# Preparing the next layer's projection weights, rope and first split during the feed-forward part

### What is the reference?

```python
def attn_layer(x, Wqkv, qs, ksc, Wo):          # x: 8 x 512 x 128, Wqkv: 128 x 3072
    q, k, v = jnp.split(x @ Wqkv, 3, -1)       # 16 heads of 64
    q = l2norm(q) * qs;  k = l2norm(k) * ksc   # one scale vector per layer
    q = q * cos * scale + rotate_half(q) * sin * scale
    k = k * cos / scale + rotate_half(k) * sin / scale
    return local_attention(q, k, v) @ Wo       # windows of 32, each sees itself and the one before

def ffn_layer(x, g, bln, W1, b1, W2, b2):      # W1: 128 x 682, W2: 341 x 128
    hg = (layernorm(x) * g + bln) @ W1 + b1
    a, gate = jnp.split(hg, 2, -1)
    return a * gelu(gate) @ W2 + b2

for i in range(6):
    x = attn_layer(shift_tokens(x), Wqkv[i], q_scale[i], k_scale[i], Wo[i]) + x
    x = ffn_layer(shift_tokens(x), ln_g[i], ln_b[i], W1[i], b1[i], W2[i], b2[i]) + x
```

### What was edited?

The raw projection weights come in three transfers, v first, then k, then q, as soon as the last query and key tiles are turned. ScalarE makes each third's high part after one of the first three groups of Gelu in the feed-forward part of the layer before; GpSimd scales the rope there in the first step, makes the low parts in the second and the first input half's low part in the third. TensorE waits for each third by itself, and for the end of the feed-forward sums only ahead of the first query projection. The feed-forward weights are split in attention slots, the high part on ScalarE in slot (1, 3), the low part on GpSimd in slot (2, 3). For the first layer the load is issued ahead of the memsets, and VectorE makes the low parts. The last layer runs the same preparation with nothing behind it that uses it.

```diff
@@ -950,6 +950,7 @@
         FFW_IN = 16 * (1 + 3 * 3 + 2 + 1)
 
         VS_IN = 16 * 8
+        THIRDS = (2, 1, 0)
 
         def placed(par, w):
 
@@ -957,7 +958,8 @@
 
         made = sem("made")
 
-        raw_in, wout_in, scale_in, ffw_in = sem("raw_in"), sem("wout_in"), sem("scale_in"), sem("ffw_in")
+        raw_in = [sem(f"raw_in_{n}") for n in "qkv"]
+        wout_in, scale_in, ffw_in = sem("wout_in"), sem("scale_in"), sem("ffw_in")
         vs_in = [sem("vs_in0"), sem("vs_in1")]
         out_done = sem("out_done")
 
@@ -1059,9 +1061,15 @@
                 eng.tensor_tensor(xl[rows, cols], half_source(s, half, rows), xh[rows, cols].bitcast(F32),
                                   ALU.subtract).then_inc(xl_made, 1)
 
+        def third(i):
+            return slice(INNER * i, INNER * (i + 1))
+
+        def last_projected(eng, lay):
+
+
+            eng.wait_ge(v_mm, 2 * (lay * (B * TPS) + CREDIT))
+
         def feed_forward(eng, step):
-
-
 
             for i in range(B // 2):
                 step(i, i + 1 if i + 1 < B // 2 else None)
@@ -1069,9 +1077,13 @@
 
         @block.sync
         def _(sp):
+            def load_out(lay):
+                sp.dma_start(w_out[:], Wout[bass.ds(lay, 1), :, :].rearrange("a (j p) d -> p (a j) d", p=P)).then_inc(wout_in, 16)
+
             def load_attention(lay):
-                sp.dma_start(w_raw, Wqkv[bass.ds(lay, 1), :, :].rearrange("a c n -> (a c) n")).then_inc(raw_in, 16)
-                sp.dma_start(w_out[:], Wout[bass.ds(lay, 1), :, :].rearrange("a (j p) d -> p (a j) d", p=P)).then_inc(wout_in, 16)
+                for i in THIRDS:
+                    sp.dma_start(w_raw[:, third(i)],
+                                 Wqkv[bass.ds(lay, 1), :, third(i)].rearrange("a c n -> (a c) n")).then_inc(raw_in[i], 16)
                 for i, v in enumerate((qs, ks)):
                     v = v[bass.ds(lay, 1), :]
                     wide = v.broadcast_to([P, HB])
@@ -1118,13 +1130,20 @@
 
                 attention(sp, lay, slot)
 
+                sp.wait_ge(qt_mm, 2 * (lay * (B * TPS) + B * TPS + CREDIT))
+                sp.wait_ge(kt_mm, 2 * (lay * (B * TPS) + B * TPS + CREDIT))
                 if prefetch:
-
-                    sp.wait_ge(attn_done, lay * (B * TPS) + B * TPS + TPS)
                     load_attention(lay + 1)
-
+                    sp.wait_ge(y_mm, lay * (B * TPS) + B * TPS + CREDIT)
+                    load_out(lay + 1)
+                else:
+                    for i in THIRDS:
+                        sp.sem_inc(raw_in[i], 16)
+                    sp.sem_inc(scale_in, 96)
+
+            load_attention(0)
+            load_out(0)
             sp.wait_ge(made, 6)
-            load_attention(0)
             with sp.Fori(0, LAYERS - 1) as lay:
                 layer(lay, True)
             layer(LAYERS - 1, False)
@@ -1145,15 +1164,16 @@
 
             pool.wait_ge(made, 6)
 
-            def layer(lay):
-
+            def scale_rope(lay):
                 pool.wait_ge(scale_in, 96 * lay + 96)
-                pool.wait_ge(attn_done, lay * (B * TPS) + TPS)
+                pool.wait_ge(rk_made, 2 * (lay * (B * TPS) + CREDIT))
+                pool.wait_ge(rq_made, 2 * (lay * (B * TPS) + CREDIT))
                 for i in range(4):
                     pool.tensor_tensor(rope[:, i, :, :],
                                        rank["const"][:, C_ROPE + i * TPS * HB:C_ROPE + (i + 1) * TPS * HB].rearrange("p (t d) -> p t d", t=TPS),
                                        bc(qk_scale[:, i, :], 1, TPS), ALU.mult).then_inc(rope_made, 1)
 
+            def layer(lay):
                 def slot(lay, s, t, ages):
                     T = number(lay, s, t)
                     mine = t1[:, t % 2, :, :]
@@ -1185,6 +1205,10 @@
                             pool.wait_ge(kn_made, at(T, 0, 1, 1))
                             split_rest(pool, lay, *new)
                             pool.wait_ge(xl_made, 2 * halves(lay, *new) + 2)
+                    if (s, t) == (2, 3):
+                        pool.wait_ge(hi1_made, lay + 1)
+                        pool.tensor_tensor(w1_lo[:], w1_raw[:], w1_hi[:].bitcast(F32), ALU.subtract).then_inc(lo1_made, 1)
+
                 attention(pool, lay, slot)
 
                 def norm(i):
@@ -1196,10 +1220,21 @@
                 def step(old, new):
                     if new is not None:
                         norm(new)
+                    if old == 0:
+                        scale_rope(lay + 1)
+                    if old == 1:
+                        last_projected(pool, lay + 1)
+                        for n, i in enumerate(THIRDS):
+                            pool.wait_ge(hi_made, 3 * (lay + 1) + n + 1)
+                            pool.tensor_tensor(w_lo[:, third(i)], w_raw[:, third(i)], w_hi[:, third(i)].bitcast(F32),
+                                               ALU.subtract).then_inc(lo_made, 1)
+                    if old == 2:
+                        split_rest(pool, lay + 1, 0, 0)
 
                 norm(0)
                 feed_forward(pool, step)
 
+            scale_rope(0)
             with pool.Fori(0, LAYERS) as lay:
                 layer(lay)
 
@@ -1299,16 +1334,21 @@
                     if t % 2 == 0:
                         pe.wait_ge(xl_made, 2 * halves(lay, s, t // 2) + 2)
                     if not score:
-                        pe.wait_ge(lo_made, 3 * lay + 3)
+                        pe.wait_ge(lo_made, 3 * lay + 1)
                     pe.wait_ge(rq_made, at(T, 1, 2, 2))
                     project(2, 0, 7, t, v_mm)
                     if s == 0 and t == 1:
                         pe.wait_ge(rk_made, at(T, 1, 2, 2))
                 pe.wait_ge(attn_done, at(T, 3, 1, 1))
                 if project_new:
+                    if not score:
+                        pe.wait_ge(lo_made, 3 * lay + 2)
                     project(1, 0, 4, t, k_mm)
                     project(1, 1, 5, t, k_mm)
                     pe.wait_ge(v_made, at(T, 1, 2, 2))
+                    if not score:
+                        pe.wait_ge(lo_made, 3 * lay + 3)
+                        pe.wait_ge(ffn_done, lay * B + B)
                     project(0, 0, 6, t, q_mm)
                 if mix:
                     turn_weights(0)
@@ -1426,10 +1466,7 @@
 
             pe.wait_ge(made, 6)
             with pe.Fori(0, LAYERS) as lay:
-
-                pe.wait_ge(ffn_done, lay * B + B)
                 pe.wait_ge(wout_in, 16 * lay + 16)
-
                 attention(pe, lay, slot)
                 feed(lay)
             for s in range(B):
@@ -1462,6 +1499,11 @@
                 cols = slice(N // 2 * half, N // 2 * (half + 1))
                 for rows in (slice(0, 64), slice(64, P)):
                     copy(xh[rows, cols], half_source(s, half, rows)).then_inc(xh_made, 1)
+
+            def high_part(lay, i):
+                act.wait_ge(raw_in[i], 16 * lay + 16)
+                last_projected(act, lay)
+                copy(w_hi[:, third(i)], w_raw[:, third(i)]).then_inc(hi_made, 1)
 
             def slot(lay, s, t, ages):
                 T = number(lay, s, t)
@@ -1539,6 +1581,9 @@
                     new = next_half(s, t)
                     if new is not None:
                         split_half(lay, *new)
+                if (s, t) == (1, 3):
+                    act.wait_ge(ffw_in, FFW_IN * lay + FFW_IN)
+                    copy(w1_hi[:], w1_raw[:]).then_inc(hi1_made, 1)
                 if list(ages) == [1, 2]:
                     act.wait_ge(attn_done, lay * (B * TPS) + 2 * TPS + TPS)
                     shift(lay, 0)
@@ -1547,6 +1592,8 @@
                 def step(old, new):
                     if new is not None:
                         shift(lay, new)
+                    if old == 2:
+                        split_half(lay + 1, 0, 0)
                     for a in range(2):
                         for j, (o, w) in enumerate(FC):
                             C = (lay * B + old * 2 + a) * 3 + j
@@ -1554,20 +1601,20 @@
                             act.wait_ge(h_made, C + 1)
                             act.activation(gel[0:w, (3 * a + j) % 2, :], PS[0:w, 2 + (6 * a + 2 * j) % 4, :], ACT.Gelu,
                                            bias=b1c[0:w, 1, j:j + 1]).then_inc(gel_made, 1)
+                        if 2 * old + a < 3:
+                            high_part(lay + 1, THIRDS[2 * old + a])
 
                 feed_forward(act, step)
 
 
             act.wait_ge(made, 6)
             copy(credit[:, 47:48], zeros[:, 0, 0:1]).then_inc(gel_made, 2)
+            high_part(0, THIRDS[0])
+            split_half(0, 0, 0)
+            for i in THIRDS[1:]:
+                high_part(0, i)
             with act.Fori(0, LAYERS) as lay:
-                act.wait_ge(raw_in, 16 * lay + 16)
-                for i in range(3):
-                    copy(w_hi[:, INNER * i:INNER * (i + 1)], w_raw[:, INNER * i:INNER * (i + 1)]).then_inc(hi_made, 1)
-                split_half(lay, 0, 0)
```

(15 more changed lines are left out.)

### What does the profiler show before the change?

How to read it: one execution, slowest core, us unless ns; L and a number is a source line. 1 busy time by engine, 2 the same in 40 slices (tenths; PEclk the granted TensorE clock), 3 DMA queues, 4 the chain that set the end, 5 groups by cost and what they waited for, 6 DMA issues and landing times.

```text
span 4106.9 us, 166302 instructions
## 1 busy us (share of the span) xinstructions
PE 3746.7 (91%) x67712; PEld 2896.9 (71%) x67712; DVE 3290.5 (80%) x6999; ACT 2182.0 (53%) x3886; POOL 2544.0 (62%) x2998
## 2 busy tenths in 40 slices
PE   3999969999889999889999889998899998899998
PEld 2555547778658787667787577786578776678776
DVE  4666649989679899678998689996789986789886
ACT  1555545666436566346665356664366653466652
POOL 3555437877427777257787077884377772578770
PEclk9999989999899999999999899999999998999999
DMA  2000002222102222112222022222022221122220
GB/s 47 9 11 6 9 25 63 58 58 59 55 22 58 58 58 58 39 41 59 59 61 50 24 62 58 58 58 56 22 58 62 59 58 33 42 60 61 58 50 21
DMA packets 155105, 191.33 MB, mean 47 GB/s; under 512 B 56390, under 2 KB 77892, under 8 KB 153540
## 3 DMA queue, kind: packets, MB, share of 16 engines
q1 hardware_dynamic: 154308, 180.27, 17.3%
HBM read 22.61 MB, written 2.10 MB: 6 GB/s over the span
## 4 chain that ended last, share of the span: by engine, by line
PE 76%; DVE 5%; issue 3%; ACT 0%; POOL 0%; DVEq 0%; DMA 0%; SPq 0%; ACTq 0%; POOLq 0%
PE PS L1225 18%; PE PS L1211 10%; PE PS L1345 9%; PE PS L1213 8%; PE PS L1249 8%; PE PS L1212 8%; PE PS L1235 7%; PE PS L1395 3%; PE PS L1339 2%; PE PS L1373 1%; PE PS L1361 1%; PE PS L1366 1%; DVE ss L1622 1%; DVE t L1615 1%; DVE m L1627 1%
## 5 line engine op out<-in xcount | busy, mean ns | idle before, releaser
L1163 POOL TENSOR_TENSOR t<-t 128x1024 f32<-128x1024 f32 x384 | 908.2, 2372 | 334.1 <-DVE t L1617 333.7
L1447 ACT ACTIVATE va<-PS 128x512 f32<-128x512 f32 x384 | 229.9, 599 | 991.1 <-PE PS L1213 990.8
L1168 POOL TENSOR_TENSOR t<-t,rn 128x1024 f32<-128x1024 f32 x384 | 723.6, 1905 | 31.0 <-POOL rn L145 31.0
L1211 PE MATMUL PS<-w_hi,xh 128*128 128x512 f32 x1152 | 519.9, 451 | 79.8 <-DVE xl L1059 63.5
L1615 DVE TENSOR_TENSOR t<-PS,rope 128x512 f32<-128x512 f32 x768 | 522.7, 681 | 25.5 <-ACT sq L1478 24.6
L1478 ACT ACTIVATE sq<-PS 128x512 f32<-128x512 f32 x768 | 455.5, 593 | 31.8 <-PE PS L1213 11.4
L1225 PE MATMUL PS<-constants,t 128*128 128x128 f32 x3072 | 450.1, 281 | 22.9 <-POOL t L1168 22.7
L1213 PE MATMUL PS<-w_lo,xh 128*128 128x512 f32 x1152 | 465.4, 404 | 0.0
L1212 PE MATMUL PS<-w_hi,xl 128*128 128x512 f32 x1152 | 464.5, 403 | 0.0
L1622 DVE TENSOR_REDUCE ss<-sq 128x16 f32<-128x1024 f32 x384 | 448.2, 1209 | 0.0
L1225 PEld LDWEIGHTS PS<-constants,t 128*128 128x128 f32 x3072 | 357.9, 143 | 71.7 <-POOL t L1168 25.6
(11 more groups left out here) (170 smaller groups left out, 8274.1 us busy)
## 6 DMA issues: line engine op xcount, KB each, us to landing
vs<-va SPq DMA_DIRECT2D x768, 130.0 KB
vs<-va SPq DMA_DIRECT2D x768, 65.0 KB
t<-in_L_ffn_Wqkv SPq DMA_DIRECT2D x6, 1536.0 KB, 6.5
w_out<-in_L_ffn_Wo SPq DMA_DIRECT2D x6, 512.0 KB, 7.5
a_normed<-in_L_attn_x SPq DMA_DIRECT2D x8, 256.0 KB, 5.2
a_xa<-a_normed SPq DMA_DIRECT2D x8, 256.0 KB, 3.1
a_xo<-in_L_attn_x SPq DMA_DIRECT2D x8, 256.0 KB, 2.9
out<-total SPq DMA_DIRECT2D x8, 256.0 KB, 3.5
```

Source lines behind the costliest of these rows:

```text
L1163: pool.tensor_tensor(mine[:, i, :], mine[:, i, :], t2[:, i, :], ALU.add).then_inc(done, 1)
L1168: pool.tensor_tensor(h, h, bc(rn[:, H * i:H * (i + 1)], 2, HB), ALU.mult).then_inc(done, 1)
L1211: pe.matmul(out, hi, w_hi, start=True, stop=False)
```

### What were the times without the change?

| what | before |
|---|---|
| median of three runs | 4103.71 us (4097.9 to 4126.6) |
| profiled execution: own time, span | 4108.69 us, 4106.9 us |
| busy over the span: PE, DVE, POOL, ACT | 91%, 80%, 62%, 53% |
| one attention stretch, 1222 to 1662 us: PE, DVE, POOL, ACT busy | 425.85, 398.52, 347.47, 264.64 us of 440 |
| one feed-forward stretch, 1127 to 1190 us: PE, DVE, ACT, POOL busy | 62.07, 44.25, 19.40, 6.85 us of 63 |
| the join behind it, 1190 to 1222 us: PE busy, granted clock | 19.03 us of 32, 0.73 |
| GpSimd add of 128x1024 (L1163), mean | 2.372 us |

### Did it help?

The kernel now needs 1.1% less time.

| | before | after |
|---|---|---|
| median | 4101.97 us (4 runs, 4097.9 to 4126.6) | 4061.39 us (4 runs, 4057.38 to 4065.56) |
| ratio to before, 95% interval | | 0.9889 [0.9849, 0.9929] |
| profiled execution: own time, span | 4108.69 us, 4106.9 us | 4060.79 us, 4059.0 us |
| busy: PE, DVE, ACT, POOL | 3746.7, 3290.5, 2182.0, 2544.0 us | 3744.3, 3281.2, 2183.8, 2608.5 us |

The change makes the program 40.6 us faster by the medians and 47.9 us faster by the two profiled spans. TensorE does the same work in the same busy time; it idles less.

The account below looks back on a forecast made before the run. TensorE was taken to set the time within layers, but not at the joins. Gains of 44 + 5 + 12 less 6 us made 55 us, so 4048 us, range 4026 to 4076.

Parts of the forecast that it names:

- start of the first layer: Ahead of the first layer: earlier load, one third awaited and rope off the path start TensorE at 600.5, not 612.7: 12 us.
- five joins between layers: Between layers: 7.7 us idle hidden under the feed-forward part, about 1.2 from granted clock and earlier rope; 5 x 8.9 = 44 us.
- drains up to the feed-forward start: At the feed-forward start: only VectorE's 0.87 us split leaves the chain, root steps stay; 6 x 0.9 = 5 us gained.
- attention slots: In attention: one more ScalarE copy (0.76 us) and a GpSimd low half (about 1.6) cost about 1 us a layer, 6 us.
- their added 4 and 12 us should fit: Under the 63 us feed-forward part: ScalarE, busy 19, and GpSimd, busy 7, have room for the moved work.
- the way to slower: GpSimd's added 14 us a layer delay its squares or scalings and land on TensorE: 84 against 61, 4127 us; slower chance 0.03.

### Why was the prediction right in direction, and where its sum missed?

It forecast 4048 us, a gain of 55 us; the medians show 40.6 us and the profiled spans 47.9 us. The account below is of the two spans; each line is a difference of starts or ends read from both traces.

| part of the span | forecast | measured |
|---|---|---|
| start of the first layer | -12 us | 24.62 to 12.60 us: -12.0 us |
| five joins between layers | -44 us | (6.97 to 0.43) and (17.40 to 16.18): 5 x -7.76 = -38.8 us |
| drains up to the feed-forward start, six layers | -5 us | 21.17 to 19.69: 6 x -1.48 = -8.9 us |
| attention slots | +6 us | 453.34 to 453.24, and -0.12 in the fill: 6 x -0.22 = -1.3 us |
| feed-forward parts, six layers | 0 | 73.43 to 75.21: 6 x 1.78 = +10.7 us |
| stage ahead of the layers, not touched | 0 | +2.4 us |
| sum | -55 us | -47.9 us |

The first row runs from VectorE's last step of the stage ahead to TensorE's first projection; a join from the end of the last feed-forward sum to the first projection, and from there to the first turned query; the drain from the first feed-forward mean to the first spread root; a feed-forward part from its first W1 matmul to its last sum.

- Main cause, as forecast: the next layer's weights and first input split were prepared in the gap between layers, and now they are ready when it begins. From the end of the last feed-forward sum to the first projection it took 6.97 us in the mean, now 0.43. Another 1.22 us come from the projections behind it: they now run at a granted clock of 1.00 (0.39 to 0.40 us a matmul), where they began at 0.50 (0.63 us), and the rope on VectorE begins sooner. With the preparation alone put back at the head of each layer, and the rest of the change kept, the kernel took 4088.98 us, 27.6 us more than with the change, and the joins were 6.8 us again. The finer waits of TensorE are worth little beside it: with its coarse waits put back alone, the joins took 0.56 us in place of 0.43.
- A size that was off: the join was put at 8.9 us, and it gave 7.76. All of the 7.72 us of idle time was counted, but 1.31 us of TensorE's own issue stay ahead of the first projection.
- The step that failed: of ScalarE's and GpSimd's work under the feed-forward part the prediction said "their added 4 and 12 us should fit", and it put the cost there at nothing. There is room on ScalarE and GpSimd, but GpSimd's low parts hold VectorE. Two root steps of 0.17 us took 2.01 and 2.31 us and ended with GpSimd's operations; one stretch of each feed-forward part, between two groups of output matmuls, grew from 7.23 to 8.67 us, 1.44 x 6 = 8.6 of the 10.7 us, and the next one from 11.61 to 11.71, another 0.6. The other 1.5 us go with the clock: from the first W1 matmul to the first output group it took 9.1 us, before and after alike, in the two of six layers where the granted clock there was 1.00, and in the other four, where its mean was 0.79 to 0.85, 10.5 to 11.0 us before and 10.9 to 11.2 after. With the low parts held until the roots were done, the roots were fast and a cast took 2.46 us in place of 0.43; the kernel stayed at 4062.36 us. With the low parts in the last step, where VectorE's steps take an input from PSUM, no step stretched and the stretch took 7.23 us again, though the kernel's 4066.22 us (4116.71 before in the same rounds) show no clear gain. GpSimd's low parts standing in VectorE's way are so the main cost of the change.
- Why the busy times did not tell it: they said that GpSimd had 56 of 63 us free; they could not say that some VectorE steps stand still while GpSimd works. The Trainium skill states such a rule on the page "SBUF — State Buffer", section "Who interferes with whom": GpSimd and VectorE share one pair of ports, and a VectorE copy, cast or tensor_scalar step between SBUF operands can need that pair and then be blocked for a whole GpSimd instruction, while one with at most one input from SBUF outside these modes is not. The traces agree in the steps that were held, the two root steps (tensor_scalar, 2.01 and 2.31 us) and the cast (2.46 us), and in those with an input from PSUM (0.75 us unchanged). They also show that not every such step is held: a tensor_scalar of 128x512 from SBUF took 0.55 us beside the low parts, as it does alone.
- The drain, from attention to the feed-forward start: 0.87 us of VectorE's split left it as expected, and the shorter drains went from 18.97 to 17.80 us in the mean, so 1.2 us each. The other 1.9 us of the row come from how many drains were of a longer kind, three of six before and two of six after, 23.4 and 23.5 us in the mean (last section).
- Not seen: the charge of 6 us for the two splits of the feed-forward weights in attention slots. The mean of a layer's slots did not change, but single layers of one trace differ by some 5 us (451.1 to 456.4 after), so a smaller charge can't be excluded.
- Not seen either: the way to slower, GpSimd's own scalings coming late for TensorE. TensorE's waits for GpSimd's scaled tile were 22.7 us in six before and 22.4 in six after.
- Partly luck: the 12 us at the first layer. The sum had no wait for the output weights in it. It had TensorE start 12.5 us after the last TensorE work of the stage ahead (600.5 against 588.0); the first third's low part and the first input split were ready 10.0 us after it (600.36 against 590.4). The output weights then held TensorE until 603.04, 12.6 us after it, and this filled the difference.
- The 7 us between 47.9 and 40.6 us are spread, not mechanism: the profiled execution of before took 4108.69 us, 7 us over its median.

What held the first layer's start can be read from the traces. TensorE's program asks there, among other things, for the first third, the first input split and the output weights. The load of the output weights now comes behind the scale vectors; it was issued at 596.07 us and landed at 602.67, and TensorE began 0.37 us later, at 603.04. In three of the runs, the two that moved GpSimd's low parts and the one with the feed-forward split put back, it landed at 600.13, 599.94 and 601.24 us and TensorE began 0.36 or 0.37 us later each time. The trace of the last of them names the load:

```profile
PE PS L1243 <- DMA w_out<-in_L_ffn_Wo: 12.7, 1, 12.7
```

What it would give to issue this load earlier, or to wait for it later, no run measured.

### What carries over to other kernels?

Work in a gap between two stages is worth the gap once it is hidden, and what remains is the engine's own issue time, so subtract that first. Before moving elementwise work to GpSimd "because it idles", list what VectorE does in the same microseconds: steps with inputs in SBUF may stand still for a whole GpSimd operation (2.0 to 2.5 us here), steps with an input from PSUM ran on. A gain in waits is read from the stretch it is in; a whole time that varies by 10 us can't judge a 5 us part.

### What was not expected of the hardware?

Drains of the same work took about 18 or about 23 us. Stretches of two drains after the change, with granted clock as the figure ahead of the DMA share:

```profile
1088.00:1097.00 9.00, 5.81 (x62) 5.08 (x47) 3.50 (x17) 4.86 (x7) 0.00 (x0) 0.88 0.21 61
1661.00:1672.00 11.00, 9.17 (x42) 8.29 (x40) 2.13 (x10) 4.88 (x7) 0.00 (x0) 0.50 0.17 50
```

And their output projections and variances, TensorE:

```profile
1090.90 2.05 PE L1385 MATMUL PS<-oT,w_out 128*128 128x128 f32 x16 [0.69 <-ACT oT L1484]
1092.79 1.84 PE L1406 MATMUL PS<-mean_w,t 128*128 128x1 f32 x16
...
1663.87 3.78 PE L1385 MATMUL PS<-oT,w_out 128*128 128x128 f32 x16 [0.69 <-ACT oT L1484]
1667.44 3.41 PE L1406 MATMUL PS<-mean_w,t 128*128 128x1 f32 x16
```

In the second drain the same matmuls took 3.78 and 3.41 us in place of 2.05 and 1.84, at a granted clock of 0.50, 1.2 of 2.4 GHz. TensorE had idled 3.52 us for ScalarE's weights shortly before, in both. What sets the second apart is a further pause among its value products, for which the profile names no releaser:

```profile
1086.32 0.21 PE L1284 MATMUL PS<-vs,shared 64*32 64x65 f32 x1 [0.20 <-issue]
...
1660.38 0.32 PE L1284 MATMUL PS<-vs,shared 64*32 64x65 f32 x2 [1.36 <-issue]
```

The seven traces hold 42 drains. All 14 of the longer kind (21.5 to 24.6 us) have such a pause, of 1.36 to 2.11 us, and spend 11.0 to 18.4 us at a granted clock of 0.50; none of the 28 shorter ones (17.7 to 19.2 us) has it, and they spend 3.4 to 6.5 us at 0.50. What causes the pause, and whether it keeps the clock down or only goes with it, stays open. How many drains are of the longer kind differs from execution to execution (three of six before, two after, four with the coarse waits), and at 4 to 6 us each this is as large as the smaller parts of this change.
